# First tile's mask combinations of the last stage in the memory of the second mask chunks, begun inside the projection; sums moved; last tile in two halves

## The edit

1. S1 to S4 of tile 0 are written to `m2[:, 1, 0]`, the memory of the second mask chunk, instead of `S`. S1 and S2 are issued inside the projection, around the first low part of the last G tile, behind waits for the store of `x1` and for the last normalised row. The load of the second mask chunk waits for six products of tile 0.
2. VectorE's order at the start of the last stage becomes S3 and S4 of tile 0, diagonals and S1 to S3 of tile 1, sums(0), S4 of tile 1, finish(0); from tile 1 on as before.
3. In the last tile, VectorE adds the bias to the self product before the sums, and the second half of the rows is finished and stored in two column halves: columns 256 to 511, whose sum is there earlier, then columns 0 to 255.
4. On TensorE the first four tiles are written out, and the loop runs over the other twelve.

```diff
@@ projection, VectorE, last chunk
                         if not ahead and k == KC - 1:
                             diagonals(dve, 0)
+                            dve.wait_ge(x1_out[1], 32 * NPAIR + 32)
+                            dve.wait_ge(h1_ready, NC * KC)
+                            combos(dve, 0, 0, 1)
                             lows(TH - 1, 1, 0, 1)
+                            combos(dve, 0, 1, 2)
                         combine(c * 2 + k // 2, k // 2, first)
@@ last stage
+        S_first = m2[:, 1, 0].rearrange("p t c -> p (t c)").rearrange("p (n t c) -> p n t c", n=4, t=TH)
+        def combination(j, n):
+            return (S_first[:, n] if j == 0 else S[:, j % 2, n]).bitcast(FP8)
+
+        def combos(dve, j, n0, n1):
+            e, kk = j // 2 % 2, j % 2
+            if j > 0 and n0 == 0:
+                diagonals(dve, j)
+            if j == 1 and n0 == 0:
+                dve.wait_ge(both_ps, 2 + NT)
+            if j >= 2 and n0 == 0:
+                dve.wait_ge(prod, 7 * (j - 2) + 6)
+            if n0 == 0:
+                dve.wait_ge(s_ready, 5 * j + 1)
+            for n, (a, b, op) in list(enumerate((
+                    (quarter(e, 1, 0, kk), quarter(e, 1, 1, kk), ALU.add),
+                    (combination(j, S1), quarter(e, 0, 0, kk), ALU.subtract),
+                    (quarter(e, 0, 0, kk), quarter(e, 1, 0, kk), ALU.subtract),
+                    (quarter(e, 0, 1, kk), combination(j, S2), ALU.subtract))))[n0:n1]:
+                if n in (S2, S4):
+                    dve.wait_ge(s_ready, 5 * j + n + 1)
+                nc.vector.tensor_tensor(combination(j, n), a, b, op, saturate=False).then_inc(s_ready, 1)
+
         def last_sync(sp):
+            sp.wait_ge(prod, 6)
             load_masks(sp, 1, 1)
@@ last_tensor
-            with pe.Fori(0, NC // 2) as cp:
+            for e in range(2):
+                for kk in range(2):
+                    tile(e * 2 + kk, kk, e, kk, e == 0 and kk == 0)
+            with pe.Fori(1, NC // 2) as cp:
@@ last_vector
+            def last_rows():
+                u = (TH - 1) % 2 * 2 + 1
+                dve.wait_ge(xs_ld[u], ((TH - 1) // 2 + 1) * 16)
+                nc.vector.tensor_tensor(xs[:, u, 1, :], xs[:, u, 1, :], bias_row, ALU.add).then_inc(rows_sum, 1)
+
+            def finish_last():
+                j, i = TH - 1, 1
+                t, n, u = j + i * TH, 2 * j + i, j % 2 * 2 + i
+                dve.wait_ge(rows_sum, 1)
+                dve.wait_ge(fin_out[i], (n // 2) * 16)
+                for q in (1, 0):
+                    v = C[:, i, q].rearrange("p (s f) -> p s f", s=2)
+                    cols = slice(q * FH, (q + 1) * FH)
+                    f, m = fin[:, i, cols], 1 - q
+                    if q == 0:
+                        dve.wait_ge(kept, 4 * j + 12)
+                    nc.vector.tensor_tensor(f, v[:, 0, :], v[:, 1, :], ALU.add).then_inc(y_ready, 1)
...
+                    nc.vector.scalar_tensor_tensor(out=f, in0=f, scalar=rdeg[:, t:t + 1], in1=xs[:, u, 1, cols],
+                                                   op0=ALU.mult, op1=ALU.add).then_inc(y_ready, 1)
...
+                    nc.vector.scalar_tensor_tensor(out=f, in0=f, scalar=0.0, in1=xs[:, u, 0, cols],
+                                                   op0=ALU.max, op1=ALU.add).then_inc(fin_ready, 1)
-            combos(0)
             for j in range(TH):
-                if j + 1 < TH:
-                    combos(j + 1)
-                sums(j)
-                finish(j, 0)
-                finish(j, 1)
+                if j == 0:
+                    combos(dve, 0, 2, 4)
+                    combos(dve, 1, 0, 3)
+                    sums(0)
+                    combos(dve, 1, 3, 4)
+                elif j + 1 < TH:
+                    combos(dve, j + 1, 0, 4)
+                    sums(j)
+                else:
+                    last_rows()
+                    sums(j)
+                finish(j, 0)
+                if j + 1 < TH:
+                    finish(j, 1)
+                else:
+                    finish_last()
@@ last_scalar
             store(TH - 1, 0)
-            store(TH - 1, 1)
+            store_half(1)
+            store_half(0)
```

More of the change, by code:

```diff
@@ L1347, in build @@
         fin_out = [sem(f"fin_out{i}") for i in range(2)]
-        prod, s_ready, kept, summed, y_ready, fin_ready, pe_passed1 = (
-            sem(n) for n in ("prod", "s_ready", "kept", "summed", "y_ready", "fin_ready", "pe_passed1"))
+        prod, s_ready, kept, summed, y_ready, fin_ready, pe_passed1, rows_sum = (
+            sem(n) for n in ("prod", "s_ready", "kept", "summed", "y_ready", "fin_ready", "pe_passed1", "rows_sum"))
         B11, B21, B22, T1, T2, T3, T4 = range(7)
         S1, S2, S3, S4 = range(4)
+        S_first = m2[:, 1, 0].rearrange("p t c -> p (t c)").rearrange("p (n t c) -> p n t c", n=4, t=TH)
         BX, BY, BZ = 4, 0, 2
@@ L1391, in multiply, with tile, comb @@
                 last.then_inc(prod, 1)
-            def tile(j, w, e, kk):
+            def tile(j, w, e, kk, first=False):
+                def comb(n):
+                    return combination(0, n) if first else S[:, w, n].bitcast(FP8)
                 pe.wait_ge(s_ready, 5 * j + 1)
@@ L1406, in tile @@
                 pe.sem_inc(pe_passed1, 1)
-                multiply(BX + w, S[:, w, S2].bitcast(FP8), T2, False)
-                multiply(BY + w, S[:, w, S1].bitcast(FP8), T1, True)
+                multiply(BX + w, comb(S2), T2, False)
+                multiply(BY + w, comb(S1), T1, True)
                 pe.wait_ge(s_ready, 5 * j + 4)
@@ L1411, in tile @@
                 pe.sem_inc(pe_passed1, 1)
-                multiply(BX + w, S[:, w, S3].bitcast(FP8), T3, False)
+                multiply(BX + w, comb(S3), T3, False)
                 pe.wait_ge(s_ready, 5 * j + 5)
@@ L1415, in tile @@
                 pe.sem_inc(pe_passed1, 1)
-                multiply(BY + w, S[:, w, S4].bitcast(FP8), B22, False)
+                multiply(BY + w, comb(S4), B22, False)
                 pe.wait_ge(summed, 3 * j + 8)
@@ L1426, in last_vector @@
         def last_vector(dve):
[L1427 to L1443, removed]
             def finish(j, i):
@@ L1464, in finish @@
                                                op0=ALU.max, op1=ALU.add).then_inc(fin_ready, 1)
+            def last_rows():
[14 more added lines that the diff above has]
+                    nc.vector.tensor_tensor(f, v[:, 0, :], v[:, 1, :], ALU.add).then_inc(y_ready, 1)
+                    dve.wait_ge(y_ready, 3 * n + 2 * m + 1)
+                    nc.vector.scalar_tensor_tensor(out=f, in0=f, scalar=rdeg[:, t:t + 1], in1=xs[:, u, 1, cols],
+                                                   op0=ALU.mult, op1=ALU.add).then_inc(y_ready, 1)
+                    dve.wait_ge(y_ready, 3 * n + 2 * m + 2)
+                    nc.vector.scalar_tensor_tensor(out=f, in0=f, scalar=0.0, in1=xs[:, u, 0, cols],
+                                                   op0=ALU.max, op1=ALU.add).then_inc(fin_ready, 1)
             def sums(j):
@@ L1486, in store, with store_half @@
                 act.dma_start(out[t * P:(t + 1) * P, :], fin[:, i]).then_inc(fin_out[i], 16)
+            def store_half(q):
+                t = NT - 1
+                act.wait_ge(fin_ready, 2 * TH + 1 - q)
+                act.dma_start(out[t * P:(t + 1) * P, q * FH:(q + 1) * FH], fin[:, 1, q * FH:(q + 1) * FH]).then_inc(fin_out[1], 16)
             act.wait_ge(tl_ready, 3 * TH)
@@ L1501, in last_scalar @@
             store(TH - 1, 0)
-            store(TH - 1, 1)
+            store_half(1)
+            store_half(0)
             for e in range(2):
-                act.wait_ge(fin_out[e], NT // 2 * 16)
+                act.wait_ge(fin_out[e], (NT // 2 + e) * 16)
         with nc.Block() as block:
```

## What the kernel has to compute

```python
# layer 0
h = relu(layernorm(x))
x = x + gat(h, adj, W, a_src, a_dst)            # 8 heads, softmax over neighbours
# layer 1
h = relu(layernorm(x))
mask = (adj > 0)                                 # 4096 x 4096
agg = mask @ h / max(deg, 1)
self_f = h @ W_self + b_self
nb_f   = agg @ W_nb + b_nb
out    = relu(concat(self_f, nb_f) @ W_comb + b_comb)
x = x + out
```

## Where the time went without the edit

| | before |
|---|---|
| median of 3 runs | 1771.33 us (1770.65 to 1773.96) |
| profiled execution, its own time | 1770.67 us |
| its span | 1768.7 us |
| TensorE busy (matmul) | 1701.2 us, 96% |
| VectorE busy | 1517.8 us, 86% |
| ScalarE busy | 1189.1 us, 67% |
| TensorE granted clock over the span | 0.985 |

### Profiler output for the unedited kernel

One profiled execution on the slowest core, in us unless ns is written; L12 is line 12 of the kernel. 1 busy time (PEld: TensorE's weight loads), 2 busy tenths in 40 slices (PEclk: granted clock), 3 DMA queues, 4 the chain that ended last, 5 costly groups with the idle time before them and its releaser, 6 DMA issues.

```text
span 1768.7 us, 49582 instructions
## 1 busy us (share of the span) xinstructions
PE 1701.2 (96%) x21282; PEld 1319.3 (75%) x21282; DVE 1517.8 (86%) x1866; ACT 1189.1 (67%) x1463; POOL 51.2 (3%) x83
## 2 busy tenths in 40 slices
PE   5799999999999999999999999999999999999998
PEld 5544499999999999999999999974444444444443
DVE  7899699999999999999999999976665876667764
ACT  4644599999999999899999999867776100001100
POOL 0023100000000000000000000000000000000000
PEclk7799999999999999999999999999999999999999
DMA  8299475555565555755544653316555444444420
GB/s 289 52 346 381 161 267 166 182 165 182 158 242 182 157 175 167 273 166 182 161 139 141 226 148 88 106 56 199 166 163 142 134 117 103 105 119 119 113 71 30
DMA packets 191134, 289.12 MB, mean 163 GB/s; under 512 B 80384, under 2 KB 113664, under 8 KB 181824
## 3 DMA queue, kind: packets, MB, share of 16 engines
q1 hardware_dynamic: 172960, 244.62, 44.0%
q0 software_dynamic: 9360, 34.87, 5.6%
q10 hardware_dynamic: 8720, 8.41, 1.4%
HBM read 219.50 MB, written 68.35 MB: 163 GB/s over the span
## 4 chain that ended last, share of the span: by engine, by line
PE 69%; DVE 22%; issue 5%; DMA 2%; ACT 2%; DVEq 0%; ACTq 0%; SPq 0%
PE PS L1030 39%; PE PS L1389 21%; PE PS L1327 6%; DVE arena L929 4%; DVE arena L935 4%; DVE arena L193 2%; DVE arena L913 2%; DMA vals_dram<-arena 2%; PE PS L261 2%; DVE arena L585 1%; DVE fused L1443 1%; DVE fused L443 1%; DVE region L1088 1%; PE PS L204 1%; DVE arena L1219 1%
## 5 line engine op out<-in xcount | busy, mean ns | idle before, releaser
L1030 PE MATMUL PS<-arena 128*128 128x130 f16 (+1 forms) x16384 | 941.7, 220 | 10.9 <-issue 9.5
L1030 PEld LDWEIGHTS PS<-arena 128*128 128x128 fp8e4 x16384 | 933.4, 98 | 12.5 <-issue 12.5
L855 ACT ACTIVATE arena<-arena,bias_j 128x1024 fp8e4<-128x1024 f32 x768 | 808.4, 1142 | 9.0 <-DVE arena L929 7.8
L929 DVE TENSOR_TENSOR arena<-arena,region 128x1024 int32<-128x1024 int32 x256 | 312.1, 1219 | 18.9 <-ACT arena L855 7.4
L935 DVE TENSOR_TENSOR arena<-arena,region 128x1024 int32<-128x1024 int32 x256 | 311.8, 1218 | 0.0
L1498 ACT ACTIVATE region<-PS 128x512 f32<-128x512 f32 x64 | 38.2, 597 | 350.0 <-PE PS L1389 348.7
L1389 PE MATMUL PS<-arena,fused 128*128 128x512 f16 x1024 | 223.6, 379 | 2.9 <-DVE fused L1443 2.9
L1389 PEld LDWEIGHTS PS<-arena,fused 128*128 128x128 fp8e4 x1024 | 100.1, 98 | 124.0 <-issue 3.4
L913 DVE TENSOR_SCALAR arena<-arena,negd_j 128x1024 uint8<-128x1024 f32 x256 | 191.4, 748 | 0.0
L1327 PE MATMUL PS<-fused,region 128*128 128x512 f16 x768 | 170.8, 379 | 0.3 <-ACT region L1256 0.3
L1389 PE MATMUL PS<-arena,region 128*128 128x512 f16 x768 | 168.5, 379 | 1.4 <-DVE region L1472 1.4
(11 more groups left out here) (156 smaller groups left out, 1160.2 us busy)
## 6 DMA issues: line engine op xcount, KB each, us to landing
arena<-vals_dram SPq DMA_DIRECT2D x256, 272.0 KB, 3.4
arena<-in_adj_dram SPq DMA_DIRECT2D x64, 1024.0 KB, 5.5
vals_dram<-arena POOLq DMA_DIRECT2D x32, 544.0 KB, 8.1
arena<-s_rows_dram SPq DMA_DIRECT2D x32, 512.0 KB, 4.6
maskT_dram<-region SPq DMA_DIRECT2D x8, 2048.0 KB, 11.2
region<-maskT_dram SPq DMA_DIRECT2D x16, 1024.0 KB, 9.6
region<-x_self_dram POOLq DMA_DIRECT2D x32, 512.0 KB, 5.0
attn_dram<-arena SPq DMA_DIRECT2D x32, 256.0 KB, 5.2
```

Source lines behind the costliest of these rows:

```text
L855: last = nc.scalar.activation(stp[:, n % SRING, j, :].bitcast(FP8), srow[:, r % 2, :], ACT.Relu, bias=bias_j[:, h, t:t + 1], scale=BIG, sa ...
L929: nc.vector.tensor_tensor(words(mp[:, n % RING]), words(stp[:, n % SRING]), mask_words(b, g), ALU.bitwise_and).then_inc(mp_ready, 1)
L1030: last = nc.tensor.matmul(PS[:, k, o:o + n], branch[:, g % RING, j, q // 2 * P:(q // 2 + 1) * P].bitcast(FP8), vt[:, t, v:v + n], start=fi ...
```

## On the chip

About level: a run takes 0.37% less time than it did.

| | before | after |
|---|---|---|
| median, 10 runs each | 1773.55 us (1770.65 to 1778.28) | 1766.42 us (1764.53 to 1770.48) |
| ratio, 95% interval | | 0.9963 (0.9950 to 0.9976) |
| profiled execution, its own time | 1770.67 us | 1769.32 us |
| its span | 1768.7 us | 1767.4 us |
| last stage begins (first product) | 1371.02 us | 1375.33 us |

A forecast was written before the change was run, and what follows sets the result against it. It took TensorE to set the last stage's end, with VectorE holding it up only at the start and in the tail. 4.3 + 0.65 - 0.3 = 4.65 us off 1771.33 gave 1766.7 us, range 1765.0 to 1769.2.

The forecast's parts named there:

- VectorE is free in the projection long enough for S1 and S2: Projection's end: VectorE, free from 1365.96 to about 1372.3, ends S1 and S2 at about 1371, before TensorE's need at 1378.1.
- Both idle times go, 4.3 us: Last stage's start: TensorE's waits of 2.92 us for S2 and 1.36 us for tile 0's sums go, 4.3 us.
- The second mask chunk comes about a microsecond before it would stall TensorE; charge 0.3 us: Tile 1: masks land at about 1403.8, its last product holds by about a microsecond; 0.3 us charged.
- The tail, 0.65 us: After the last copy: six half-width operations, not four full-width ones, end at about 1765.5 instead of 1766.15; 0.65 us gained.
- The strongest way to slower: Second mask chunk's load lands some 7 us later, TensorE stalls 6 us, about 1772.5 us; slower by over 0.2%: 0.04.

## Looking back

### Why the prediction was right, and where its terms were off

In the last stage VectorE forms four mask combinations S1 to S4 for each tile, and adds partial results (the sums) that the tile's last product on TensorE waits for. The change forms S1 and S2 of tile 0 already inside the projection, moves the sums of tile 0 ahead of S4 of tile 1, and finishes the last tile in halves. The prediction said 1766.7 us, a gain of 4.65 us: 4.3 from two waits of TensorE at the start of the stage, 0.65 from the tail, less 0.3 for a late mask load. Measured were 1766.42 us and a gain of 6.6 us by the ratio 0.9963 (4.3 to 8.9 us). The last stage, from its first product to the end of the span, got 5.6 us shorter in the traces (397.7 to 392.1 us). That the predicted time is off by only 0.3 us is partly luck: the kernel before had a median of 1771.33 us over its first three runs, from which the prediction subtracted, and 1773.55 us over ten. The gain came out 1 us larger by the stage and 2 us larger by the ratio.

**The main cause is that TensorE no longer waits at the start of the last stage.** Before, it idled 2.92 us until VectorE had formed S2 of tile 0, and 1.36 us until VectorE, behind tile 1's combinations, had formed the sums. After, it has no idle time in the stage. With S1 and S2 alone moved back behind the projection a wait of 2.8 us returned and the stage took 395.0 us. The whole times say the same: the three kernels that form S1 and S2 early (the changed one, the one with the sums moved back, the one with the last tile whole) have ratios of 0.9963, 0.9974 and 0.9974 to the kernel before, and the two that form them behind the projection 1.0008 and 1.0001. The steps:

- *VectorE is free in the projection long enough for S1 and S2.* Right: they ran from 1370.4 to 1375.2, and the last combination of G behind them still waited 1.4 us for ScalarE. The `x1` store that they depend on held nothing up.
- *Both idle times go, 4.3 us.* Right in size, and 0.3 us short: 4.6 us went between the first product and the last copy, the two waits of 4.28 us and 0.3 us that do not show as idle time; that each wait interrupts the stream of matmuls is the likely reason. The prediction let the sums come in time because they stand behind three combinations. With S1 and S2 early that order hardly matters: with the sums put back behind all four, the stage took 392.14 us, 0.1 us more. The early start of S1 and S2 alone takes away both waits, since VectorE then reaches the sums 19.4 us behind the stage's first product instead of 23.9. The order does help where S1 and S2 are late: with them alone moved back the second wait stayed away. With both moves undone it did not show as TensorE's idle time either, because the granted clock had fallen behind the first wait and cost 1.7 us; that stage of 396.7 us is no proof of the second wait.
- *The second mask chunk comes about a microsecond before it would stall TensorE; charge 0.3 us.* The margin was right: the sums ended 1.1 us before TensorE wanted them. The charge was not needed, since in that run the landing of 11.1 us (11.4 in the row it was taken from) left TensorE alone. A charge for a chance does not belong in the likeliest case.
- *The tail, 0.65 us.* The right mechanism, mis-sized: 1.0 us. The operations ended 0.74 us earlier, and the end of the span followed the last operation 2.28 us later instead of 2.55, which the prediction had left out; the last store is half as large. With the last tile finished and stored whole the 2.55 us were back and the stage took 393.1 us.
- *The strongest way to slower: the mask load lands some 7 us later and stalls TensorE by 6 us.* It did not come about, but the mechanism is real. With the load held back by one product the masks came 7.2 us later, TensorE idled 6.05 us, and the stage took 400 us. Half of these 7.2 us were the later request, and most of the other half another load (the self rows of tile 2) that now ran beside the masks: with it requested later, the landing was 2.7 us shorter. The change lies about a microsecond from this edge.

One more term was in no sum. Behind an idle time the granted clock sometimes fell. In the trace with both moves undone an idle time of 2.78 us was followed by matmuls at the lower level, which cost 1.7 us more; in the trace with S1 and S2 alone moved back 2.78 us were followed by none. The profile before shows no fall behind its 2.92 us, but other executions may have had one. That could be part of why the ratio says 6.6 us and the traces 5.6, and of why the kernel with S1 and S2 moved back was level with the one before (ratio 1.0008, 0.9996 to 1.0021) when its stage was 2.7 us shorter. The granted clocks of the single runs fit it: their mean is 0.9825 over the 51 runs of the three kernels with the first wait (the one before, and those with S1 and S2 or both moves undone) and 0.9837 over the 30 runs of the three without, and a fall like the one seen takes about 0.001 from the mean of a run (1.7 us lost in 1770). It is not shown: the clock of the first 200 us scatters by more than that (0.86 and 0.89 in two traces), each kernel has one trace, and the interval of the main result holds 5.6 us anyway.

The stage is now at TensorE's pace. Its 1,792 matmuls take 215.8 ns each ((31.24 - 0.38) / 143, where 0.38 us is the duration of one), 386.7 us, against 387.0 us between the first product and the last copy. The Trainium skill (TensorE: Matmul & The Clock Gate, "Wait — 56ns, not 53.3ns?") gives 215.7 ns from start to start at 512 columns and 2.4 GHz, and 426.7 ns at 1.2 GHz; this case's traces agree, with 215.8 ns, and 0.43 us between weight loads where the clock had fallen.

### What to carry to other kernels

At the border of two stages look for the engine that is idle just before the other one starts to wait for it, and move only the first operations of its chain across: here two operations of 2.3 us removed two waits of TensorE, the second for free, because everything behind them came earlier. When the moved work borrows memory that a transfer was to fill, follow the delayed transfer to its last consumer, write down the margin, and list the transfers that start near it; being late by a little can cost more than that little. When the difference is a few microseconds of a long kernel, compare the stage in the traces beside the medians, compare each move alone, and ask whether an undone change costs what it should by the way it should: a length can come out right for another reason.

### What the runs showed of the hardware

- **A short idle time of TensorE can cost over one and a half times its length: 4.5 us for 2.78 us in one trace.** Windows of the run with both moves undone, around the idle time from 1383.2 to 1385.96; the first line has the column heads, and PEclk is the granted clock:

```profile
core 0: us, PE busy (x) PEld busy (x) DVE busy (x) ACT busy (x) POOL busy (x), PEclk, DMA share, GB/s
1376.00:1386.00 10.00, 7.22 (x35) 3.11 (x33) 7.98 (x9) 3.37 (x5) 2.14 (x4) 1.00 0.52 202
1386.00:1390.00 4.00, 4.00 (x11) 1.42 (x12) 3.97 (x2) 0.00 (x0) 0.00 (x0) 0.57 0.22 88
1390.00:1400.00 10.00, 10.00 (x48) 4.55 (x47) 9.83 (x7) 1.19 (x2) 0.00 (x0) 1.00 0.00 0
```

  The clock fell just behind TensorE's idle time. The 0.57 between 1386 and 1390 is a mean of the two levels, 2.4 and 1.2 GHz: from 1386.5 to 1389.6 it was 0.50, and behind that 1.00 again. PE counts as fully busy all the while. The price was 1.73 us behind 2.78 us of idle time, 1.42 behind 3.37 and 1.82 behind 6.05; behind 2.78 us in another trace, and behind 2.92, there was none.

- **Two loads that overlap delay each other.** The two mask loads of 1 MB each ran at about 218 GB/s while alone. The later of them landed 11.1 to 11.2 us after its issue when the self rows (1 MB) were requested 7.3 us or more behind the first, and 14.9 us when they were requested 5.4 us behind; the self rows then landed 8.9 us after their issue instead of 6.4 (medians of their two halves). With the self rows requested after the masks were there the masks took 12.2 us, with a 256 KB store in the middle of their transfer.
